# Moving the stores of a sign-convolution kernel from the sync engine's queue to the scalar engine's

**Trace summary.** The page is one execution under the profiler, slowest core; times in us unless marked ns, Lnnn a source line. Parts: engine busy times, 40 slices in busy tenths (PEclk is TensorE's granted clock), DMA queues, the critical chain, the costliest instruction groups (busy, mean ns, idle before and its releaser), DMA issues.

```text
span 1523.7 us, 32179 instructions
## 1 busy us (share of the span) xinstructions
PE 1310.0 (86%) x12800; PEld 1298.3 (85%) x12800; DVE 903.2 (59%) x1062; ACT 530.1 (35%) x1281; POOL 4.2 (0%) x18
## 2 busy tenths in 40 slices
PE   0999989979987889798799879898987998798992
PEld 0999989979987889798799879898987998798992
DVE  6666656646654556466766556565655665465661
ACT  0443434333342333333233333333332334233340
POOL 1000000000000000000000000000000000000000
PEclk9999989988986989698879969897888898788996
DMA  9999999999999999999999999999999999999997
GB/s 223 232 261 277 281 262 282 271 274 278 264 282 268 257 282 277 281 281 276 271 281 276 299 270 289 266 269 283 277 288 271 272 278 287 275 273 275 284 268 213
DMA packets 807521, 414.20 MB, mean 272 GB/s; under 512 B 4236, under 2 KB 807052, under 8 KB 807388
## 3 DMA queue, kind: packets, MB, share of 16 engines
q1 hardware_dynamic: 807388, 412.09, 110.0%
HBM read 206.55 MB, written 205.52 MB: 270 GB/s over the span
## 4 chain that ended last, share of the span: by engine, by line
DMA 54%; SPq 27%; PE 14%; issue 2%; ACT 1%; DVE 1%; ACTq 0%
DMA out_dram<-slots 48%; SPq L130 16%; PE conv L259 13%; SPq L134 10%; DMA slots<-x_dram 6%; ACT unread L211 1%; PE averages L237 1%; SPq L160 1%; DVE slots L317 0%; DVE bands L276 0%; SPq L168 0%; SPq L139 0%; ACTq L210 0%; ACT stats L203 0%
## 5 line engine op out<-in xcount | busy, mean ns | idle before, releaser
L259 PE MATMUL conv<-signs,bands 112*128 112x112 fp8e4 x12288 | 1292.2, 281 | 5.9 <-issue 5.9
L259 PEld LDWEIGHTS conv<-signs,bands 112*128 112x128 fp8e4 x12288 | 1255.1, 119 | 8.4 <-issue 8.3
L317 DVE TENSOR_TENSOR slots<-slots,conv 112x896 f32<-112x896 f32 x512 | 556.8, 1088 | 450.8 <-PE conv L259 450.1
L211 ACT ACTIVATE unread<-slots 112x896 uint8<-112x896 f32 x512 | 481.8, 942 | 211.2 <-DMA slots<-x_dram 210.9
L307 DVE TENSOR_SCALAR signs<-slots,stats 112x896 fp8e4<-112x896 f32 x512 | 348.4, 681 | 128.4 <-ACT stats L203 128.4
L203 ACT COPY stats<-averages 112x2 f32<-112x2 f32 x256 | 41.0, 160 | 742.5 <-PE averages L237 742.5
L237 PEld LDWEIGHTS averages<-stats,averager 112*112 112x112 f32 x512 | 84.8, 210 | 187.3 <-ACT unread L211 117.2
L237 PE MATMUL averages<-stats,averager 112*112 112x2 f32 x512 | 84.9, 235 | 178.3 <-ACT unread L211 148.1
L211 ACT ACTIVATION_READ_ACCUMULATOR unread<-slots 112x1 f32 x512 | 96.0, 187 | 0.0
L300 DVE TENSOR_TENSOR bands<-mask,pattern 112x672 uint32<-112x672 uint32 x32 | 25.9, 850 | 0.0
L279 DVE TENSOR_SCALAR bands<-bands 112x6144 f32<-112x6144 f32 x1 | 3.4, 3359 | 11.1 <-DMA bands<-kern_dram 11.1
(11 more groups left out here) (5 smaller groups left out, 0.5 us busy)
## 6 DMA issues: line engine op xcount, KB each, us to landing
slots<-x_dram SPq DMA_DIRECT2D x128, 1568.0 KB, 14.6
out_dram<-slots SPq DMA_DIRECT2D x128, 1568.0 KB, 14.4
bands<-kern_dram SPq DMA_DIRECT2D x6, 126.0 KB
bands<-kern_dram SPq DMA_DIRECT2D x2, 84.0 KB
bands<-kern_dram SPq DMA_DIRECT2D x2, 42.0 KB
```

Source lines behind the costliest of these rows:

```text
L211: nc.scalar.activation(unread[:, g % 2, :, :], slots[:, slot, :, g * GC:(g + 1) * GC], ACT.Copy, accum_out=stats[:, slot, g:g + 1]).then_i ...
L259: product = nc.tensor.matmul(sums_to[:, c, 0:W], bands[:, at:at + FULL], signs[:, g % SIGN_BUFS, dw:dw + W, c], start=dw == 0, stop=dw == ...
L317: nc.vector.tensor_tensor(here, here, buffer[0:H, :, 0:W].rearrange("p c w -> p w c"), ALU.add).then_inc(added, 1)
```

**Old kernel.**

| what | us |
|---|---|
| median of 3 runs | 1514.09 (1512.06 to 1519.05) |
| span of the profiled execution | 1523.7 |
| TensorE busy | 1310.0 (86%) |
| VectorE busy | 903.2 (59%) |
| scalar engine busy | 530.1 (35%) |
| DMA traffic | 414.20 MB, 272 GB/s over the span |

**Task.**

```python
def _gn(v, G=32, eps=1e-5):
    B_, H_, W_, C_ = v.shape
    g = v.reshape(B_, H_, W_, G, C_ // G)
    m = jnp.mean(g, axis=(1, 2, 4), keepdims=True)
    s = jnp.var(g, axis=(1, 2, 4), keepdims=True)
    return ((g - m) / jnp.sqrt(s + eps)).reshape(v.shape)

def _L0_conv_ref(x, kernel):
    xq = ste_sign(x)          # +1 where x >= 0, else -1
    kq = ste_sign(kernel)
    kh, kw, C, mult = kernel.shape
    rhs = kq.reshape(kh, kw, 1, C * mult)
    return jax.lax.conv_general_dilated(xq, rhs, window_strides=(1, 1), padding='SAME',
        feature_group_count=C, dimension_numbers=('NHWC', 'HWIO', 'NHWC'))

x = x + _L0_conv_ref(_gn(x), L0_conv_kernel)
```

**Modification.** The sync engine issues loads alone; each refill waits for the stores of its chunk. The scalar engine issues the four stores of unit u - 1 after its sums of unit u, in its own program order, behind a wait for all additions of unit u - 1. The last unit's stores come at the end.

```diff
@@ -130,20 +99,10 @@
                 sp.dma_start(slots[:, slot, j * CW:(j + 1) * CW, :],
                              dram_chunk(x, u, j)).then_inc(loaded[slot], 16)
 
-            def store(u, slot, j):
-                sp.dma_start(dram_chunk(out, u, j),
-                             slots[:, slot, j * CW:(j + 1) * CW, :]).then_inc(stored[slot][j], 16)
-
-            def turn(u, slot, round_, refill):
-
-                sp.wait_ge(added, GROUPS * (u + 1))
-                for j in range(CHUNKS + STORE_LEAD):
-                    if j < CHUNKS:
-                        store(u, slot, j)
-                    k = j - STORE_LEAD
-                    if refill and k >= 0:
-                        sp.wait_ge(stored[slot][k], 16 * (round_ + 1))
-                        load(u + SLOTS, slot, k)
+            def refill(u, slot, round_):
+                for j in range(CHUNKS):
+                    sp.wait_ge(stored[slot][j], 16 * (round_ + 1))
+                    load(u + SLOTS, slot, j)
 
             for j in range(FIRST_CHUNKS):
                 load(0, 0, j)
@@ -167,9 +126,9 @@
             rounds = refills // SLOTS
             with sp.Fori(0, rounds) as r:
                 for s in range(SLOTS):
-                    turn(r * SLOTS + s, s, r, True)
-            for u in range(rounds * SLOTS, UNITS):
-                turn(u, u % SLOTS, u // SLOTS, u < refills)
+                    refill(r * SLOTS + s, s, r)
+            for u in range(rounds * SLOTS, refills):
+                refill(u, u % SLOTS, u // SLOTS)
             for s in range(SLOTS):
                 for j in range(CHUNKS):
                     sp.wait_ge(stored[s][j], 16 * len(range(s, UNITS, SLOTS)))
@@ -214,13 +173,25 @@
                     if g % PAIR == PAIR - 1:
                         pair_means(u, slot, g // PAIR)
 
+            def unit_stores(u, slot):
+                act.wait_ge(added, GROUPS * (u + 1))
+                for j in range(CHUNKS):
+                    act.dma_start(dram_chunk(out, u, j),
+                                  slots[:, slot, j * CW:(j + 1) * CW, :]
+                                  ).then_inc(stored[slot][j], 16)
+
             for u in range(SLOTS):
                 unit_sums(u, u, 0, after_first=u > 0)
+                if u > 0:
+                    unit_stores(u - 1, u - 1)
             with act.Fori(1, UNITS // SLOTS) as r:
                 for s in range(SLOTS):
                     unit_sums(r * SLOTS + s, s, r)
+                    unit_stores(r * SLOTS + (s - 1), (s - 1) % SLOTS)
             for u in range(UNITS // SLOTS * SLOTS, UNITS):
                 unit_sums(u, u % SLOTS, u // SLOTS)
+                unit_stores(u - 1, (u - 1) % SLOTS)
+            unit_stores(UNITS - 1, (UNITS - 1) % SLOTS)
 
 
 
```

More of the change, by code:

```diff
@@ L53 @@
 FIRST_CHUNKS = 1
-STORE_LEAD = 1
 PAIR = 2
```

**Predicted.** Bound: the scalar engine blocked in its store issues between units. A 17 us block less the vanished 6.6 us wait gives 10.4 us for each of some 30 units, 310 us; 1514 + 310 is about 1825 us, range 1640 to 1930.

**After the run.** The kernel now needs 34.3% more time.

The changed kernel takes 2035.79 us (2034.30 to 2040.61, 4 runs) against 1514.53 us before: 1.3435 times the time before, 95% interval 1.339 to 1.3481. It is slower, as forecast, but by 521 us instead of 311, and the time lies above the range.

A forecast was written before the change was run, and what follows sets the result against it.

The forecast's parts named there:

- slower, as forecast: Whole kernel: the change makes it slower than the 1514 us before, about 1825 us; chance of slower 0.85.
- an issue blocks until the queue has room, and the block lands on the sums: Scalar engine, between one unit's last mean and the next unit's first sum: store issues wait there for earlier transfers to drain.
- the size of the block: Scalar engine between units: all but 1.4 of four stores drain before the fourth is accepted, 2.6 x 6.5 = 17 us.
- the share of the refills: During the block: refills share the engines, but the first store's refill latency partly leaves the stores alone; 17 us estimated.
- up to 23 us: Block in the scalar engine when refills, released as chunks land, share the engines: up to 23 us, against 17 undisturbed.
- The wait for loads that vanished: Before a unit's first sum: the wait of 6.6 us a unit disappears inside the block, as loads have slack.
- The time after the last addition: End of the kernel: the tail stays as before, adding nothing to the forecast.
- 312 us forecast: Added time over the units: 10.4 us more for each of some 30 units, given as 310 us.
- The prediction's strongest rival: Scalar engine's queue accepts four stores in under 6 us, two queues close gaps: about 1485 us; chance of faster 0.10.
- at most closed gaps: Transfers, in the strongest way to the other side: two parallel queues close the gaps in them, about 1485 us.

The follow-up runs named there:

- spread stores: Changed kernel, but the scalar engine issues the four stores one at a time, after the second, fourth, sixth and eighth pair of its sums: 1419.77 us.

**Why the prediction had the sign right and the size wrong.**

**The main cause, shown.** The scalar engine is blocked inside its own DMA issues: in the stretch shown, a burst of four stores of 1568 KB holds it for 22.4 us between two units' sums, and over the whole kernel the sums wait 23.0 us a time, 688.7 us in 30 blocks. TensorE needs these sums for the averages of the next unit's first pair, so it stops too, for 20.4 us in that stretch. With the same stores issued by the same engine one at a time, 10 us apart, the kernel took 1419.8 us instead of 2035.8 us. In two bursts of two it took 1734.8 us. With the burst of four moved 30 us earlier it took 2035.5 us again. Lateness isn't the cause: with the sync engine issuing everything, but the stores as late as in the changed kernel, it took 1584.4 us.

**Right: an issue blocks until the queue has room, and the block lands on the sums.** The prediction read this from the kernel before, where an issue took 0.37 us into an empty queue and 5.73 us in mid-kernel. After the change the four issues took 0.32, 4.62, 7.43 and 9.56 us. Placing the stores behind the sums doesn't hide them. The scalar engine is only 26% busy, but in this program it starts a pair's sums only once the averages of the pair before have come; it waits 3 us for those, and that is all that an issue there can use.

**Wrong: the size of the block.** The prediction put it at 17 us, 2.6 chunks of 6.5 us (a chunk is one store, a quarter of a unit). It took the share of the refills, the loads that go into a slot as its stores land, as small, because the first of them comes late. That was the step that failed, in both its parts. The block is 23.0 us. With refills cut to one column of 28 it was 18.8 us, so the refills' share is 4.2 us. The remaining 1.8 us were missing from the sum for stores alone: 18.8 us are three chunks at the 6.3 us that they took there, not 2.6. The refill does come late: in a burst that began at 736.63 us the sync engine issued it at 745.47 us, and up to 749 us the stores had the engines nearly to themselves, 0.74 MB in the last 3 us. But from 750 to 754 us the loads moved 0.94 MB and the stores 0.06 MB. So the stores all but stopped for 4 us, and that falls into the fourth issue: 9.56 us, against 5.1 and 6.9 us in the two bursts looked at with refills of one column.

The prediction had named up to 23 us for a block with the refills' share, without a working. With it the same sum gives 1514 + 30 x 16.4 = 2006 us, which lies within 30 us of the measured time and outside its own range of 1640 to 1930 us.

**Two smaller terms.** The wait for loads that vanished was put at 6.6 us a unit, the whole span's 210.9 us divided by 32, so 198 us for 30 blocks. But 33.4 us of the 210.9 are the first load, which both kernels wait for, and 177.5 us vanished. The time after the last addition was forecast to stay and grew by 14.5 us; the last eight stores are issued in 43.15 us from 1985.03 us on, so stores of the last unit but one were still in the way when the last addition ended. For the profiled executions the terms close: 312 us forecast (30 x 10.4), 179 us of larger blocks (688.7 - 30 x 17), 20.5 us of smaller savings (198 - 177.5) and 14.5 us at the end, less 10.4 us of shorter waits for averages, are 515 us, the difference of the spans. The medians differ by 521 us, since the profiled execution of the kernel before was further above its median than that of the changed one.

**The other way out was real, but not for a burst.** The prediction's strongest rival was that the stores' own queue takes them in under 6 us and two queues close the gaps, 1485 us. For four at once it takes 22 us. For one at a time it happened, and the kernel was faster than that rival: 1419.8 us.

**Is the issuer's time small?** The Trainium skill, "DMA: Bandwidth & Descriptors", section "Issuing engines are not separate DMA queues", says that DMAs started from several engines run on the same 16 DMA engines and interleave, and that this saves only the issuer's time, "which is usually small relative to the DMA itself". The first half agrees with the trace: the stores on their own queue drained more slowly with refills beside them, a block of 23.0 us against 18.8. The second half doesn't hold here: in a burst an issue takes up to 9.56 us where a store lands in 17.9 us.

**What to carry to other kernels.**

Before moving large DMA issues to a compute engine, read the duration of one issue into an empty queue and into a busy one: here 0.3 us against 5 to 10 us. Only the first is cheap, so issue them singly, at intervals longer than one transfer takes to drain (here 10 us against some 6 us), in gaps of the engine that are longer than the issue; then the move is a gain (here 6.5% over the kernel before). Low busy time of the engine is no evidence of room when another engine needs its results within a few microseconds. No run here changed the size of a store, so whether a queue's room counts transfers, packets or bytes stays open.

**What the runs showed of the hardware beyond that.**

- Loads on one queue and stores on another moved more than both on one: 304 GB/s between 700 and 800 us with spread stores, 279 GB/s in the kernel before in the same stretch, and 325 GB/s in the changed kernel just after a burst. The prediction had expected at most closed gaps. Why one queue stays below isn't settled by these runs; in the kernel before, the sync engine also waited 168.8 us for stores to land before it issued refills, but its DMA engines showed the same busy share, 1.12.
- The stores alone, on one queue, moved 255 GB/s over a burst of 17.9 us that began with an empty queue.
- A load that joined a queue of stores from another queue nearly stopped them for 4 us (15 GB/s) before the two shared.
- Where TensorE had stood still, its granted clock afterwards was lower: 0.50, the level of 1.2 GHz, from 762 to 767 us after a standstill of 20.4 us in the changed kernel, 0.94 on average from 767 to 797 us. The 48 matmuls of a pair of groups took 5.07 us at the lower clock too, and only the averages took longer, 0.53 us instead of 0.28, so this cost next to nothing here.
- TensorE pauses nine times in every one of these kernels with no releaser shown, once every three units, where its loop over three units starts again (ten passes, so nine returns). A pause took 2.6 to 5.0 us in the kernel before, 2.3 to 4.2 us in the changed kernel, 4.0 to 5.7 us with single stores and 5.5 to 6.2 us with bursts of two, but 1.6 to 2.1 us with the burst of four moved earlier and with refills of one column. In the two pauses of the moved burst looked at, no transfer ran (0 GB/s), in three of the changed kernel's they ran at 342 to 345 GB/s. That the return of the loop is the cause, and that transfers lengthen it, fits these numbers but was not tried.
